# A context rounding moved one unit forward in ScalarE's program, and a softmax scale moved from the maxima to the query copy

## The chip, the cores and the metric

One core of one Trainium2 chip runs the whole program. The metric is the device time of one execution in microseconds (us). The engines are TensorE (PE), VectorE (DVE), ScalarE (ACT), GpSimd (POOL) and SyncE (SP), which here only issues DMAs; PEld is TensorE's weight load.

## The reference

A cross attention over a context and then a SwitchHead attention, each with a layer norm ahead and a residual sum behind. Sizes: B = 16 sequences of S = 112 tokens, D = 256; the context has 375 tokens; the first attention has 16 heads of 16, the second 8 heads of 128 with 8 experts, 2 of them chosen.

```python
# cross attention: tau[b], delta[b, key]
scores = einsum('bhqd,bhkd->bhqk', q, k) * tau + delta
x = x + softmax(scores / sqrt(16)) @ v @ Wo.T + bo
# SwitchHead attention on n = layernorm(x)
q = einsum('bsd,hpd->bhsp', n, q_w);  k = einsum('bsd,hpd->bhsp', n, k_w)
v = einsum('bshep,bshe->bhsp', einsum('bsd,hedp->bshep', n, v_w), gate_v)
att = softmax(einsum('bhqp,bhkp->bhqk', q, k) * 128 ** -0.5)
ctx = einsum('bhqk,bhkp->bqhp', att, v)
x = x + einsum('bshep,hepd->bsd', ctx[:, :, :, None] * gate_o[..., None], o_w)
```

## The kernel before

Three blocks run one after the other: `cross_block` (0 to about 387 us of the span), `attend_block` (to about 893 us) and `output_block`. In each, every engine has a program of its own in a fixed order written out by hand, and semaphores tie them. Products that need more than TensorE's fast format are made of a high part, rounded by ScalarE or GpSimd, and a low part, which is what the rounding left.

**The cross attention.** A step `b` has twelve units, `u` = 0 to 11. In each unit ScalarE takes the exponential of one tile of transposed scores of sequence `b` (`softmax`, L431), for which TensorE has made the product (`scores_t`, L727). Between them lies the preparation of later sequences. In TensorE's order: at unit 0 the transposition of the second half of the maxima (`max_transpose(b, 1)`, L716) and the first key projection of `b + 2` (`k_project`, L640); at unit 6 two thirds of the value projection of `b + 2` (`v_project`, also L640) and `max_transpose(b + 1, 0)`; at unit 8 the last third of `v_project` and `output_project(b - 1)`; at unit 10 the last `scores(b + 1, 7)`, from which VectorE takes the last maximum (L569). Then VectorE copies the four heads' maxima twice side by side (`v.tensor_copy(nmd[:, n], ...)`, L574, 16 elements a partition, SBUF to SBUF) for the transposition. The transposed maxima of the first half go out at unit 7 as two small DMAs (`first_maxima`, L366) into rows of `qst`, and `scores_t(b + 1, 0)` waits for these.

The context of sequence `b + 3` takes this way: ScalarE loads `cst` at unit 0, rounds it (`c_high`, L382), GpSimd takes the rest (`c_low`, L278), and TensorE reads both in `k_project(b + 3, 0)` at unit 0 of the next step. `c_high(b + 3)` waits for the DMA and, since `ch` is a single buffer, for the end of `v_project(b + 2, 2)`. GpSimd's order in a step is `q_low` (L288), `residual` (L294), `v_split` (L301 to L305), `inverse_root` (L282), `c_low` (L278), `inverse_root2` (L309).

**The values** (`unit`, L1289, and `unit_pair`, L1159) lie from about 390 to 722 us.

**The attention part** goes over eight pairs `p` of sequences. TensorE: `scores` of both sequences (L1319), then eight projections `project(p + 1, m)` of the next pair (L1306; m = 0 to 3 are queries, 4 to 7 keys), with `transposes` (L1328) and `context` (L1338) between them. Two PSUM banks take the projections by turns, so `project(p + 1, m)` waits for VectorE's copy of m - 2 (`qk_copy`, L1181). VectorE starts a pair with `maxima` for both sequences: four times a reduction out of PSUM (L1172) and a multiplication of its four numbers by the scale (L1175), and only then the copies. ScalarE takes 16 exponentials (L1052), which wait for the scaled maxima, between them the copies of the context (`context`, L1060), and at the pair's end the rounding of one head's output weights (`weight_high`, L111, 1 MB that a DMA brings). GpSimd divides by the sums (`normalise`, L981) and after that takes the low part of those weights (`o_low`, L985: 2048 elements a partition). `transposes(2p - 1)` waits for ScalarE's copies of `context(2p - 2)`. At p = 5 SyncE also issues the first loads of the output block.

**The output block** (L1508, L1486, L1502, L1547, L1548) combines the experts.

Of the kernel before, what the change touches and what calls it, by code (L numbers as in the profile page):

```python
# [18 lines left out]
ALU = mybir.AluOpType  # L19
# [3 lines left out]
B, S, D = 16, 112, 256  # L23
# [4 lines left out]
H, E, P = 8, 8, 128  # L28
# [92 lines left out]
def cross_block(nc, t, dr):  # L121
# [5 lines left out]
    with ExitStack() as ctx:  # L127
        def sb(name, shape, dt=F32):
            return ctx.enter_context(nc.sbuf_tensor("a_" + name, shape, dt))
# [28 lines left out]
        nm = sb("nm", [S, 2, 2, QUAD]); nmd = sb("nmd", [S, 2, 2, 2, QUAD])  # L158
# [9 lines left out]
        PS = ctx.enter_context(nc.psum_tensor("ps1", [128, 8, 512], F32))  # L168
# [16 lines left out]
        def has(b):  # L185
            return 0 <= b < B
# [158 lines left out]
        def _(act):  # L345
            a = nc.scalar

            def load_ctx(b):
                act.wait_ge(s["c_lo"], b)
                act.dma_start(cst[:], dr["ctxT"][b]).then_inc(s["ctx_in"], 16)  # L350

            def load_x(b):
                act.wait_ge(s["xn"], b)
                act.dma_start(xin[:], dr["x"][b]).then_inc(s["x_in"], 16)

            def load_residual(b):
                if b:
                    act.wait_ge(s["x2"], b)
                    act.wait_ge(s["x1_out"], 16 * b)
                act.dma_start(xb[:], dr["x"][b]).then_inc(s["xb_in"], 16)  # L360
# [12 lines left out]
            def load_values(b):  # L373
                if b >= 2:
                    act.wait_ge(s["v_hi"], b - 1)
                act.dma_start(t["v_full"][:, :, b * VCH:b * VCH + VCH], dr["vw"][:, :, b * VCH:b * VCH + VCH]).then_inc(s[f"vst_in{b % 2}"], 16)
# [7 lines left out]
            def x_copy(b):  # L384
                act.wait_ge(s["xT"], b + 1)
                if b:
                    act.wait_ge(s["qp"], b)
                a.copy(xt[:], tbank).then_inc(s["xt"], 1)

            def k_high(b, m):  # L390
                if b:
                    act.wait_ge(s[f"k_in{m}"], 64 * b)
                act.wait_ge(s["kp"], KD * b + m + 1)
                a.activation(kh[:, m], PS[:, 6, 0:SKP], ACT.Identity, bias=bk[:, m:m + 1]).then_inc(s["k_hi"], 1)

            def q_high(b):
                act.wait_ge(s["qf"], 2 * b + 2)
                if b:
                    act.wait_ge(s["q_in"], 96 * b)
                a.copy(qh[:], qf[:]).then_inc(s["q_hi"], 1)  # L400

            def max_high(b, n):
                act.wait_ge(s["mT"], 2 * b + n + 1)
                if 2 * b + n:
                    act.wait_ge(s["m_lo"], 2 * b + n)
                a.copy(mr[:], PS[0:4 * QUAD, 4, KD * S + n * S:KD * S + n * S + S]).then_inc(s["m_hi"], 1)

            def weighted_copy(b):
                act.wait_ge(s["pv"], 2 * b + 2)
                if b:  # L410
                    act.wait_ge(s["oT"], b)
                a.copy(od[:], PS[:, 5, 0:4 * S]).then_inc(s["od"], 1)
# [7 lines left out]
            def x2_high(b):  # L420
                act.wait_ge(s["x2T"], b + 1)
                if b:
                    act.wait_ge(s["x2_out"], 16 * b)
                a.copy(x2s[:, 0], tbank).then_inc(s["x2_hi"], 1)

            def softmax(b, u):
                act.wait_ge(s["st_sc"], UN * b + u + 1)
                n = UN * b + u
                if n >= RING:
                    act.wait_ge(s["pv"], (n - RING) // (UN // 2) + 1)  # L430
                a.activation(pf[n % RING][:], PS[0:KC, 2 + n % 2, 0:4 * S], ACT.Exp).then_inc(s["p"], 1)  # L431

            def step(b):
                for u in range(UN):
                    if has(b):
                        softmax(b, u)
                    if u == 0 and has(b):
                        max_high(b, 1)
                    if u == 0 and has(b + 3):
                        load_ctx(b + 3)  # L440
                        load_x(b + 3)
                    if u == 0 and has(b + 2):
                        k_high(b + 2, 0)
                    if u == 1 and has(b + 1):
                        load_values(b + 1)
                    if u == 1 and has(b + 2):
                        x_copy(b + 2)
                    if u == 2 and has(b - 1):
                        load_residual(b - 1)
                    if u == 2 and has(b - 1):  # L450
                        weighted_copy(b - 1)
                    if u == 4 and has(b + 2):
                        q_high(b + 2)
                        k_high(b + 2, 1)
                    if u == 4 and has(b - 2):
                        x2_high(b - 2)
                    if u == 6 and has(b + 1):
                        max_high(b + 1, 0)
                    if u == 7 and has(b + 1):
                        first_maxima(b + 1)  # L460
                    if u == 7 and has(b - 1):
                        attention_copy(b - 1)
                    if u == 9 and has(b + 3):
                        c_high(b + 3)
                    if u == 11 and has(b - 1):
                        store_x1(b - 1)
# [11 lines left out]
            for b in range(-2, B + 2):  # L478
                step(b)
# [341 lines left out]
def attend_block(nc, t, dr):  # L821

    with ExitStack() as ctx:
        def sb(name, shape, dt=F32):
            return ctx.enter_context(nc.sbuf_tensor("b_" + name, shape, dt))

        scale = float(P) ** -0.5
# [11 lines left out]
        ea = sb("ea", [128, G, E]); eb = sb("eb", [128, G, E]); oh1 = sb("oh1", [128, G, E])  # L839
        gate = sb("gate", [128, G, E]); gate_o = sb("gate_o", [128, G, E])  # L840
        gm, gr, rank, route = t["gm"], t["gr"], t["rank"], t["route"]
        nm, nms, den, rden = t["nm"], t["nms"], t["den"], t["rden"]
        x2r, acc, sel_hi, sel_lo, sel_full = t["x2r"], t["acc"], t["sel_hi"], t["sel_lo"], t["sel_full"]
        qk, att, attT, cs, vb, ow = t["qk"], t["att"], t["attT"], t["cs"], t["vb"], t["ow"]
        PS = ctx.enter_context(nc.psum_tensor("ps2", [128, 8, 512], F32))
        s = {n: ctx.enter_context(nc.semaphore("b_" + n)) for n in (
            "late_in0", "late_in1", "late_in2", "late_hi", "late_lo", "route_in", "qkw_hi", "qkw_lo", "sel_hi", "sel_lo", "rank",
            "x2a_in0", "x2a_in1", "lgp", "lg", "ex", "gs", "gate", "gate_o", "gTp", "gT", "gT_out",
            "qkp", "qk", "scp", "nm", "nms", "exp", "rden", "att", "attTp", "attT",
            "vp", "v0", "acc", "v_sum", "v_out0", "v_out1", "vb_in0", "vb_in1", "cxp", "cs", "c_out")}  # L850
        block = ctx.enter_context(nc.Block())
        ident = t["ident"]
# [144 lines left out]
        def _(act):  # L997
# [47 lines left out]
                             scale=gate[:, H * (i - GROUPS[group(i)][0]) + h, e:e + 1]).then_inc(s["v0"], 1)  # L1045

            def exponentials(b, i):
                act.wait_ge(s["nms"], 2 * b + i + 1)
                if i == 0 and b >= 2:
                    act.wait_ge(s["attTp"], 2 * (b - 1))  # L1050
                for h in range(4 * i, 4 * i + 4):
                    a.activation(att[b % 2][:, h], PS[0:S, 2 + 2 * (b % 2) + i, (h % 4) * S:(h % 4 + 1) * S], ACT.Exp,  # L1052
                                 bias=nms[:, b % 2, h:h + 1], scale=scale, accum_out=den[:, b % 2, h:h + 1]).then_inc(s["exp"], 1)

            def context(b):
                for i in range(2):
# [38 lines left out]
        def _(dve):  # L1095
            v = nc.vector
# [70 lines left out]
            def maxima(b):  # L1167
                for i in range(2):
                    dve.wait_ge(s["scp"], 2 * b + i + 1)
                    if i == 0 and b >= 2:  # L1170
                        dve.wait_ge(s["exp"], H * (b - 1))
                    v.tensor_reduce(nm[:, b % 2, 4 * i:4 * i + 4], PS[0:S, 2 + 2 * (b % 2) + i, 0:4 * S].rearrange("p (m s) -> p m s", m=4),  # L1172
                                    AX.X, ALU.max, negate=True).then_inc(s["nm"], 1)
                    dve.wait_ge(s["nm"], 2 * b + i + 1)
                    v.tensor_scalar(nms[:, b % 2, 4 * i:4 * i + 4], nm[:, b % 2, 4 * i:4 * i + 4], scale, None, ALU.mult).then_inc(s["nms"], 1)  # L1175

            def qk_copy(p, m):
                dve.wait_ge(s["qkp"], NQ * p + m + 1)
                if p and m == 0:
                    dve.wait_ge(s["scp"], 4 * p)  # L1180
                v.tensor_copy(qk[:, 2 * m:2 * m + 2], PS[:, m % 2, 0:4 * S].rearrange("p (m j s) -> p m j s", m=2, j=2)).then_inc(s["qk"], 1)  # L1181

            def inverse(b):
                dve.wait_ge(s["exp"], H * b + H)
# [412 lines left out]
def build(nc, dr):  # L1597
    with ExitStack() as ctx:
        t = {"ident": ctx.enter_context(nc.sbuf_tensor("ident", [128, 128], F32))}
# [39 lines left out]
        t["gr"] = kept("b_gr", [128, 3, GB * H])  # L1639
        t["rank"] = kept("b_rank", [128, E])  # L1640
        t["route"] = kept("b_route", [128, 1])
        for n in ("nm", "nms", "den", "rden"):
            t[n] = kept("b_" + n, [S, 2, H])
        t["ow"], = passing(nc, ("c_ow", [P, H * E, 2, D], F32R))
        t["ow_full"] = passing(nc, *((f"c_ow_full{h}", [P, E, 2, D], F32) for h in range(H)))
# [28 lines left out]
```

## Time and profile before

| | |
|---|---|
| median of 3 runs | 1237.0 us (1230.65 to 1239.38) |
| profiled execution, its own time | 1231.46 us |
| its span | 1229.6 us |
| TensorE busy, share of the span | 1110.4 us, 90% |
| VectorE | 916.3 us, 75% |
| ScalarE | 461.3 us, 38% |
| GpSimd | 194.0 us, 16% |

Busy time counts an engine as busy while an instruction runs on it, also while that instruction is held up after its start. A duration that is longer than that of others of the same form therefore has a wait in it that no idle row shows.

### The profile page before, as it was taken

To read this page: it belongs to the slowest core of one execution; us is meant where nothing else is said; L and a number is where in the kernel's file an instruction comes from. 1 tells how busy PE (TensorE), PEld (TensorE's weight loads), DVE (VectorE), ACT (ScalarE), POOL (GpSimd) and SP (SyncE) were. 2 spreads that over 40 slices of the span, in tenths; PEclk is the share of its full clock that TensorE was granted. 3 is DMA by queue.
4 is the path that set the end of the run, shared out by engine and by line. 5 is a ranking of instruction groups with operands and counts; after the bars stand their busy time and mean duration, and the time that the engine had idled before them with its cause. 6 is when DMAs were issued, how large, how long until landed. Compare 5 with 4: busy or idle time off the path is not lost. (4 is left out here: it accounts for less than half of the span.)

```text
span 1229.6 us, 21925 instructions
## 1 busy us (share of the span) xinstructions
PE 1110.4 (90%) x7682; PEld 946.9 (77%) x7682; DVE 916.3 (75%) x2016; ACT 461.3 (38%) x1128; POOL 194.0 (16%) x177
## 2 busy tenths in 40 slices
PE   3788888888876999999999999989879999999998
PEld 2577676777765777888888889989867888888887
DVE  4576767677744789798688766666479889889997
ACT  2144444445442323322222223443543334334443
POOL 5132323232321300000000003433311000000000
PEclk9699999999986999999999999999989999999999
DMA  5778878777726111100100124548485775775753
GB/s 120 132 122 147 126 148 138 147 122 148 115 59 197 66 50 35 50 27 28 55 18 18 54 81 126 147 133 236 136 263 173 231 240 179 230 241 188 234 189 111
DMA packets 169911, 161.63 MB, mean 131 GB/s; under 512 B 61132, under 2 KB 162208, under 8 KB 169824
## 3 DMA queue, kind: packets, MB, share of 16 engines
q1 hardware_dynamic: 156976, 143.97, 45.7%
q10 hardware_dynamic: 12848, 16.53, 5.2%
q8 instruction: 52, 0.85, 0.3%
q14 instruction: 35, 0.29, 0.1%
HBM read 113.71 MB, written 22.53 MB: 111 GB/s over the span
## 5 line engine op out<-in xcount | busy, mean ns | idle before, releaser
L1547 PE MATMUL ps<-c_ow,c_wh 128*128 (+1 forms) x896 | 318.9, 401 | 12.4 <-DVE c_wl L1502 12.3
L1548 PE MATMUL ps<-c_ow,c_wl 128*128 (+1 forms) x896 | 252.3, 282 | 0.0
L1159 DVE SCALAR_TENSOR_TENSOR b_acc<-ps,b_gate,b_acc 128x128 f32<-128x128 f32 x672 | 184.6, 342 | 55.1 <-ACT b_acc L1044 54.1
L1547 PEld LDWEIGHTS ps<-c_ow,c_wh 128*128 128x128 f32 x896 | 170.4, 190 | 55.4 <-issue 11.2
L1486 ACT CAST c_wh<-ps 128x512 fp32r<-128x512 f32 x224 | 131.5, 588 | 192.0 <-DVE ps L1508 152.5
L1289 PE MATMUL ps<-v_hi,b_x2r 128*128 128x512 f32 x560 | 184.3, 400 | 2.6 <-DVE b_acc L1159 2.6
L1548 PEld LDWEIGHTS ps<-c_ow,c_wl 128*128 128x128 f32 x896 | 170.9, 191 | 0.0
L1502 DVE TENSOR_TENSOR c_wl<-ps,c_wh 128x512 fp32r<-128x512 f32 x224 | 153.7, 687 | 19.7 <-ACT c_wh L1486 11.0
L1044 ACT ACTIVATE b_acc<-ps,b_gate 128x128 f32<-128x128 f32 x224 | 80.8, 370 | 231.3 <-PE ps L1289 205.4
L1508 DVE TENSOR_TENSOR ps<-c_cx,c_gb 128x512 f32<-128x512 f32 x224 | 154.1, 711 | 17.9 <-DMA c_gb<-gscr 12.2
L569 DVE TENSOR_REDUCE a_nm<-ps 112x2 f32<-112x750 f32 x128 | 119.6, 935 | 62.2 <-PE ps L702 62.1
L431 ACT ACTIVATE a_pf<-ps 125x448 f32<-125x448 f32 x192 | 101.3, 548 | 83.3 <-PE ps L727 82.5
L1289 PEld LDWEIGHTS ps<-v_hi,b_x2r 128*128 128x128 f32 x560 | 106.4, 190 | 29.0 <-DVE b_acc L1159 3.5
L1289 PE MATMUL ps<-v_lo,b_x2r 128*128 128x512 f32 x280 | 111.5, 398 | 0.0
L1289 PE MATMUL ps<-b_late_hi,b_x2r 128*128 128x512 f32 x336 | 110.6, 396 | 0.0
L727 PE MATMUL ps<-a_qst,a_kst 128*125 128x224 f32 x384 | 84.8, 311 | 21.2 <-DMA a_qst<-a_mx 11.0
L981 POOL TENSOR_TENSOR b_att<-b_att,b_rden 112x896 f32<-112x896 f32 x16 | 26.9, 1684 | 407.1 <-DVE b_rden L1187 407.1
L702 PE MATMUL ps<-a_kst,a_qst 114*112 114x376 f32 x256 | 74.0, 372 | 17.1 <-DVE a_nm L569 14.9
L1306 PE MATMUL ps<-b_x2a,b_qk_hi 128*128 128x224 f32 x512 | 88.6, 277 | 0.0
L727 PEld LDWEIGHTS ps<-a_qst,a_kst 128*125 128x125 f32 x384 | 60.3, 193 | 33.6 <-ACT a_pf L431 28.9
L1306 PE MATMUL ps<-b_x2a,b_qk_lo 128*128 128x224 f32 x256 | 72.9, 285 | 8.5 <-DVE b_qk L1181 8.5
L1306 PEld LDWEIGHTS ps<-b_x2a,b_qk_hi 128*128 128x128 f32 x512 | 78.8, 194 | 0.0
(155 smaller groups left out, 1668.9 us busy)
## 6 DMA issues: line engine op xcount, KB each, us to landing
c_gb<-gscr SPq DMA_DIRECT2D x56, 1024.0 KB, 5.1
a_kst<-a_kh SPq DMA_DIRECT2D x64, 188.0 KB
c_ow_full<-in_ow SPq DMA_DIRECT2D x8, 1024.0 KB, 7.3
vscr<-b_acc SPq DMA_DIRECT2D x14, 512.0 KB, 2.6
b_vb<-vscr SPq DMA_DIRECT2D x16, 448.0 KB, 4.3
cscr<-b_cs SPq DMA_DIRECT2D x32, 224.0 KB, 2.5
c_cx<-cscr SPq DMA_DIRECT2D x7, 1024.0 KB, 5.8
a_kst<-a_kl SPq DMA_DIRECT2D x32, 188.0 KB
```

Of the source, the lines that this page charges most:

```text
L431: a.activation(pf[n % RING][:], PS[0:KC, 2 + n % 2, 0:4 * S], ACT.Exp).then_inc(s["p"], 1)
L569: v.tensor_reduce(nm[:, n, :, g % QUAD], PS[0:S, 0:2, 0:SK], AX.X, ALU.max, negate=True).then_inc(s["mx"], 1)
L727: m = mm(PS[0:KC, 2 + n % 2, j * 2 * S:(j + 1) * 2 * S], kst[b % 3][:, i, KC * c:KC * c + KC], qst[b % 3][:, i], start=True, stop=True)
L1044: a.activation(acc[i % 2][:, half, h], PS[:, bank(i, n), 0:P], ACT.Copy, scale=gate[:, H * (i - GROUPS[group(i)][0]) + h, e:e + 1]).then_i ...
L1159: v.scalar_tensor_tensor(out=acc[i % 2][:, half, h], in0=PS[:, bank(i, n), k * P:(k + 1) * P], scalar=gate[:, H * (i - GROUPS[group(i)][0] ...
L1289: m = mm(PS[:, bank(i, n)], x2r[:, i % X2_RING, l, k], expert_columns(r, k, h, half * 512), start=(c == 0), stop=(c == 5))
L1306: ins = mm(PS[:, m % 2, 2 * j * S:2 * (j + 1) * S], l[:, k, c], x2a[p % 2][:, r, k], start=(n == 0), stop=(n == 5))
L1486: a.copy(wh[q][:], w[q]).then_inc(s["w_hi"], 1)
L1502: v.tensor_tensor(wl[q][:], w[q], wh[q][:].bitcast(F32), ALU.subtract).then_inc(s["w_lo"], 1)
L1508: v.tensor_tensor(w[q], spread(cx[slot][:, h], 1, 2), gb[odd][:, 2 * q:2 * q + 2], ALU.mult).then_inc(s["w"], 1)
L1547: mm(PS[:, 4 + 2 * slot + i], wh[q][:, e, r], ow[:, he], start=(first and e == 0), stop=False, skip_group_check=True)
L1548: m = mm(PS[:, 4 + 2 * slot + i, 0:D], wl[q][:, e, r], ow[:, he, 0], start=False, stop=False, skip_group_check=True)
```

## The change

In `cross_block`, ScalarE's `c_high(b + 3)` comes after the softmax of unit 8 in place of unit 9. In `attend_block`, the multiplication of the negated maxima by the scale on VectorE is dropped with its semaphore and its tensor; the copies of the four query projections multiply by the scale, and the exponentials take the maxima as they are, with no scale of their own. The copies of the key projections stay.

```diff
-                    if u == 9 and has(b + 3):
+                    if u == 8 and has(b + 3):
                         c_high(b + 3)
...
             def exponentials(b, i):
-                act.wait_ge(s["nms"], 2 * b + i + 1)
+                act.wait_ge(s["nm"], 2 * b + i + 1)
...
                     a.activation(att[b % 2][:, h], PS[0:S, 2 + 2 * (b % 2) + i, (h % 4) * S:(h % 4 + 1) * S], ACT.Exp,
-                                 bias=nms[:, b % 2, h:h + 1], scale=scale, accum_out=den[:, b % 2, h:h + 1]).then_inc(s["exp"], 1)
+                                 bias=nm[:, b % 2, h:h + 1], accum_out=den[:, b % 2, h:h + 1]).then_inc(s["exp"], 1)
...
                     v.tensor_reduce(nm[:, b % 2, 4 * i:4 * i + 4], PS[0:S, 2 + 2 * (b % 2) + i, 0:4 * S].rearrange("p (m s) -> p m s", m=4),
                                     AX.X, ALU.max, negate=True).then_inc(s["nm"], 1)
-                    dve.wait_ge(s["nm"], 2 * b + i + 1)
-                    v.tensor_scalar(nms[:, b % 2, 4 * i:4 * i + 4], nm[:, b % 2, 4 * i:4 * i + 4], scale, None, ALU.mult).then_inc(s["nms"], 1)
 
             def qk_copy(p, m):
...
-                v.tensor_copy(qk[:, 2 * m:2 * m + 2], PS[:, m % 2, 0:4 * S].rearrange("p (m j s) -> p m j s", m=2, j=2)).then_inc(s["qk"], 1)
+                projected = PS[:, m % 2, 0:4 * S].rearrange("p (m j s) -> p m j s", m=2, j=2)
+                if 2 * m < H:
+                    v.tensor_scalar(qk[:, 2 * m:2 * m + 2], projected, scale, None, ALU.mult).then_inc(s["qk"], 1)
+                else:
+                    v.tensor_copy(qk[:, 2 * m:2 * m + 2], projected).then_inc(s["qk"], 1)
```

## Rows read from the trace of the kernel before

**Rows 1.** Groups by line, VectorE: busy us, mean ns of one | idle before, releaser.

```profile
L1181 DVE COPY b_qk<-ps 128x448 f32<-128x448 f32 x64 | 39.4, 623 | 45.7 <-PE ps L1306 45.2 <-issue 0.3
...
L1175 DVE TENSOR_SCALAR b_nms<-b_nm 112x4 f32<-112x4 f32 x32 | 23.3, 729 | 1.1
...
L574 DVE COPY a_nmd<-a_nm 112x16 f32<-112x16 f32 x32 | 19.2, 601 | 3.2
```

**Rows 2.** Timeline of one step, 229 to 238 us: start, us, engine, line.

```profile
229.06 0.26 PE L716 MATMUL ps<-ident,a_nmd 112*16 112x112 f32 x1
...
233.27 0.28 PE L640 MATMUL ps<-a_wv_hi,a_ch 128*125 128x256 f32 x1
...
234.66 0.54 ACT L431 ACTIVATE a_pf<-ps 125x448 f32<-125x448 f32 x1 [1.57 <-PE ps L727]
235.10 0.81 ACT L382 CAST a_ch<-a_cst 128x752 fp32r<-128x752 f32 x1
...
235.99 1.77 POOL L278 TENSOR_TENSOR a_cl<-a_cst,a_ch 128x752 fp32r<-128x752 f32 x1 [4.80 <-ACT a_ch L382]
...
236.68 0.45 PE L727 MATMUL ps<-a_qst,a_kst 128*125 128x224 f32 x2 [0.95 <-DMA a_qst<-a_mx]
...
236.70 1.10 DVE L574 COPY a_nmd<-a_nm 112x16 f32<-112x16 f32 x1
...
237.85 0.27 PE L716 MATMUL ps<-ident,a_nmd 112*16 112x112 f32 x1 [0.72 <-DVE a_nmd L574]
```

**Rows 3.** Waits from 60 to 370 us: us in total, times, longest.

```profile
PE ps L716 <- DVE a_nmd L574: 8.5, 13, 1.0
...
PE ps L727 <- DMA a_qst<-a_mx: 8.5, 7, 1.9
```

**Rows 4.** Timeline, GpSimd and VectorE side by side at 227.5 us.

```profile
227.51 0.73 POOL L294 TENSOR_TENSOR a_xb<-a_xb,a_bo 112x256 f32<-112x256 f32 x1 [0.57 <-DMA a_xb<-in_x]
...
227.68 0.42 DVE L542 TENSOR_TENSOR a_af<-ps,a_rs 112x256 f32<-112x256 f32 x1
```

**Rows 5.** Two lines of VectorE: duration ns minimum, median, maximum.

```profile
L519 DVE TENSOR_SCALAR a_qf<-ps,a_bq,a_tau x32: 382/385/393, 20.7 to 328.9; 128x112 f32<-128x112 f32 x32
...
L1175 DVE TENSOR_SCALAR b_nms<-b_nm x32: 169/169/4449, 734.7 to 880.5; 112x4 f32<-112x4 f32 x32
```

**Rows 6.** Timeline, pair 4 of the attention part.

```profile
817.30 4.58 POOL L985 TENSOR_TENSOR c_ow<-c_ow_full,c_ow 128x2048 fp32r<-128x2048 f32 x1 [2.47 <-ACT c_ow L111]
...
817.68 4.22 DVE L1175 TENSOR_SCALAR b_nms<-b_nm 112x4 f32<-112x4 f32 x1
...
823.95 0.37 PE L1306 MATMUL ps<-b_x2a,b_qk_lo 128*128 128x224 f32 x1 [1.93 <-DVE b_qk L1181]
```

**Rows 7.** Windows from pair to pair (1 to 6), columns PE, PEld, DVE, ACT, POOL, clock, DMA.

```profile
750.57:770.59 20.02, 19.47 (x179) 19.10 (x177) 12.40 (x22) 8.47 (x36) 6.45 (x3) 1.00 0.60 166
770.59:793.20 22.61, 20.88 (x179) 20.66 (x178) 13.94 (x23) 8.95 (x38) 7.95 (x3) 0.92 0.57 150
793.20:816.24 23.04, 20.93 (x179) 20.67 (x178) 14.31 (x23) 8.79 (x38) 7.93 (x3) 0.93 0.52 146
816.24:837.73 21.49, 19.47 (x179) 19.10 (x177) 14.14 (x22) 10.77 (x40) 8.31 (x4) 1.00 0.55 157
837.73:858.52 20.79, 19.48 (x179) 19.11 (x177) 13.43 (x22) 7.00 (x35) 7.57 (x3) 1.00 0.94 267
858.52:877.52 19.00, 19.00 (x179) 19.00 (x178) 10.39 (x23) 10.10 (x39) 7.90 (x3) 1.00 0.37 110
```

**Rows 8.** Waits from 725 to 905 us, TensorE's on the query and key copies.

```profile
PE ps L1306 <- DVE b_qk L1181: 7.5, 5, 2.1
```

**Rows 9.** Timeline, pair 6: ScalarE's weights and context copies, TensorE's transposes.

```profile
860.33 1.91 ACT L111 CAST c_ow<-c_ow_full 128x2048 fp32r<-128x2048 f32 x1 [9.97 <-DMA c_ow_full<-in_ow]
862.15 0.95 ACT L1060 COPY b_cs<-ps 128x448 f32<-128x448 f32 x2
...
863.37 0.93 PE L1328 MATMUL ps<-ident,b_att 112*112 112x112 f32 x8
```

More of the change, by code:

```diff
@@ L841, in attend_block @@
         gm, gr, rank, route = t["gm"], t["gr"], t["rank"], t["route"]
-        nm, nms, den, rden = t["nm"], t["nms"], t["den"], t["rden"]
+        nm, den, rden = t["nm"], t["den"], t["rden"]
         x2r, acc, sel_hi, sel_lo, sel_full = t["x2r"], t["acc"], t["sel_hi"], t["sel_lo"], t["sel_full"]
@@ L848, in attend_block @@
             "x2a_in0", "x2a_in1", "lgp", "lg", "ex", "gs", "gate", "gate_o", "gTp", "gT", "gT_out",
-            "qkp", "qk", "scp", "nm", "nms", "exp", "rden", "att", "attTp", "attT",
+            "qkp", "qk", "scp", "nm", "exp", "rden", "att", "attTp", "attT",
             "vp", "v0", "acc", "v_sum", "v_out0", "v_out1", "vb_in0", "vb_in1", "cxp", "cs", "c_out")}
@@ L1641, in build @@
         t["route"] = kept("b_route", [128, 1])
-        for n in ("nm", "nms", "den", "rden"):
+        for n in ("nm", "den", "rden"):
             t[n] = kept("b_" + n, [S, 2, H])
```

## The prediction

> **What bounds the kernel now.** I read the page first: TensorE is busy for 90% of the span, so a gain has to come out of TensorE's gaps or out of stretches in which it runs slowly. Then I read the groups of VectorE by line, because both edits touch work beside it. The reader should compare a mean duration with the size of the operation. The copy L574 moves 16 elements and has a mean of 601 ns; the scaling L1175 writes 4 elements and has a mean of 729 ns; the copy L1181 moves 448 elements and takes 623 ns [rows 1]. The first two are too long for what they do, and the minimum and maximum of L1175 (169 and 4449 ns) say that it is now and then held up [rows 5]. Third, I laid the timelines of VectorE and GpSimd side by side, once for each stage.
>
> In the attention part the scaling started at 817.68 and ended at 821.90; GpSimd's weight subtraction L985 ran from 817.30 to 821.88 [rows 6]. In the cross attention the copy L574 started at 236.70 and ended at 237.80; GpSimd's `c_low` ran from 235.99 to 237.76 [rows 2]. Both operations of VectorE end with the one of GpSimd: both read and write SBUF and are held until GpSimd is through. That stall is the same thing in both stages, and each edit takes one side of it away. The Trainium skill says why, in "SBUF — State Buffer", section "SBUF: two separate sides": GpSimd and a VectorE operation in a two-port mode take a shared port pair as an exclusive lock for the whole instruction. By that rule, the trace agrees, with 4.22 us for a 4-element operation.
>
> Last, the waits, for who pays. In the cross attention TensorE's transposition of the maxima L716 waited 13 times for L574, 8.5 us [rows 3]. In the attention part TensorE waited 5 times for the copies that queue behind the held scaling, 7.5 us [rows 8]. There, the pair in which nothing was held took 19.00 us with TensorE busy for all of it; the five in which something was held took 20.02 to 23.04 us [rows 7]. Two of these also show a mean granted clock of 0.92 and 0.93, so some of their time is slow work after the gap and no idle time.
>
> **Edit 1, c_high one unit sooner.** Moved: one ScalarE instruction of 0.81 us; no DMA moves with it, and the two issues nearest to it in ScalarE's order (the first maxima at unit 7, the store of x1 at unit 11) keep their neighbours. At unit 8 it waits for the end of `v_project(b + 2, 2)`, whose last product starts at 233.27 and takes 0.28, so 233.55 [rows 2]. ScalarE has nothing to do then: it sat idle for 1.57 us until 234.66, when the softmax of unit 9 began. The rounding would run from about 233.6 to 234.4, inside that gap. Queued behind the wait on ScalarE are the softmaxes of units 9 to 11, and TensorE's `scores_t` of unit 11 waits for the first of them. The margin is 0.25 us, so I cost this at nothing; beyond that margin each step would pay the excess at most, up to 0.5 us, and part of it would vanish in TensorE's wait for the DMA of the maxima at the next unit 0 (0.95 us here [rows 2]).
>
> `c_low` follows 0.08 us after the rounding's end, so it moves from 235.99 to 237.76 back to about 234.5 to 236.26. The copy L574 starts at 236.70, set by the last maximum, and is then no longer held: it takes 0.18 us as its unheld half does (the mean of 601 ns over 32 is roughly that of 0.18 and 1.1), and ends at 236.88 in place of 237.80. What is late next is `scores_t` of the next unit 0, which starts when the DMA of the maxima lands, 236.68 here; TensorE takes up L716 about 0.29 us after the start of that product when nothing holds it (0.29 and 0.34 us in the two steps where that is so), which gives 236.97. So L716 moves from 237.85 to between 236.93 and 237.0. Measured from the other L716 of the step (229.06), it is 8.79 us now and 7.9 after. Here the DMA lands 7.62 us after that L716, in the other steps that I looked up 7.4 to 7.8; the gain of a step is therefore 0.70 to 0.92 us, and I take 0.84. `k_project` behind it needs the same `c_low`, which is early too. The contexts 3 to 15 are rounded this way, 13 steps; in the first TensorE waited for the DMA anyway (no gain), in the next for less (0.6). Sum: 11 x 0.84 + 0.6 = **9.8 us**. Low end: the 7.8 us that these 12 steps had idle ahead of L716 (8.5 [rows 3] without one later step that has no `c_low`, 0.7), and less if DMA takes it (below); high end 12 x 0.92 = 11.0.
>
> With `c_low` out of the way, GpSimd's next operation, a reciprocal root of one number a partition (0.55 us), comes to lie at 236.2 to 236.8, across the start of L574. The same section of the Trainium skill would have it take the lock as well, small as it is. L574 would then end at about 236.96 and not 236.88, under 0.1 us a step and 1 us in all; the sum goes without it.
>
> **Edit 2, the scale.** Removed: 32 scalings. Unheld, one is 0.17 us [rows 5]; 32 of them are 5.4 of the 23.3 us [rows 1], so 17.9 us were hold, in pairs 1 to 5. In pair 6 the subtraction comes after the maxima, since the weights that it needs were rounded only at 862.24 [rows 9]. After the edit the maxima are reductions out of PSUM alone, 0.62 us each, which end within their 0.62 us beside GpSimd's work now. Then TensorE finds its two PSUM banks free when it comes to the third projection, the gap goes, and the slow clock that followed it in pairs 2 and 3 goes too. I take 19.00 us for each of the pairs 1 to 5: 20.02 + 22.61 + 23.04 + 21.49 + 20.79 = 107.95, minus 95.00, is **12.95 us**. Low end: only the 7.5 us of TensorE's waits [rows 8].
>
> Added: the 32 query copies become multiplications by a constant out of PSUM. No row has that form. The copy of the same 448 elements takes 0.62 us [rows 1]; L519, a multiplication and an addition out of PSUM, takes 385 ns for 112 elements [rows 5], 0.11 us more than the copy's rate of 448 elements in 0.47 us and its 0.15 us start would give. So 0.62 to 0.73 us, near the copy. VectorE waits 0.7 us for TensorE ahead of a copy (45.2 us over 64 [rows 1]), so the copies of one projection have 0.62 + 0.71 = 1.33 us, and anything below that is hidden: nothing on the path. That is also the point from which it would cost. Out of PSUM, L519 was never held in 32 times (maximum 393 ns [rows 5]), so I don't expect a hold on the scaled copies. ScalarE's exponentials cost the same with or without a scale.
>
> Given back: the weights of head 5. In pair 5 the loads of the output block fill the DMA engines (share 0.94 [rows 7]) and the 1 MB of weights landed at 860.33, for which ScalarE waited 9.97 us; its context copies behind them ended at 863.10, and TensorE's transposes, which need them, began at 863.37 [rows 9]. That is 0.27 us of slack. A transfer that is bound by traffic does not come sooner because pair 5 is 1.79 us shorter, so I let TensorE wait about **1.5 us** here (0 to 1.8). In the last pair the four scalings lie on the chain to the exponentials, 0 to 0.7 us; I take 0.4.
>
> Edit 2: 12.95 - 1.5 + 0.4 = 11.9 us. Values and output blocks start after a block's end and their loads with them; they shift as a whole, at no gain.
>
> **The sum.** 9.8 + 11.9 = 21.7 us. From the profiled execution's 1231.46 us that is 1209.8. The three runs have their median 5.5 us above it. Some of such a difference may be slow clock behind a gap, of which the change removes some, so I don't carry all of it: 1237.0 - 21.7 = 1215.3, and I say 1214.
>
> **The rivals.**
> A. *The DMA takes over in the cross attention.* With the hold gone, `scores_t` of unit 0 waits for the maxima's rows alone; the DMA engines work for most of such a step, and TensorE waited for these rows 7 times, 8.5 us [rows 3]. If they do not move with the step, edit 1 gives 0 to 3 us. For it: the landing already is the nearest thing behind. Against it: the DMA engines are idle for a moment at each step's end, so no backlog is carried. Time: 1237 - 11.9 = 1225.
> B. *Only the idle time comes back in the attention part* (the slow clock has another cause, or ScalarE's wait for weights sets the pairs): 7.5 - 1.5 = 6.0 in place of 11.9, so 1237 - 15.8 = 1221. For it: ScalarE waits for weights at each pair's end. Against it: the weights are issued relative to the pair's own work.
> C. *The hold is wider than I read it* and catches what reads SBUF as second operand or scales on its way into SBUF. Place one: `c_low` at its new place lies beside L547 and the norm's statistics, which precede the last maximum; held to 236.3, they would push it and L574 to about 238.5, 0.7 us later than now, 12 times, +8. Place two: the scaled copies, held by the subtraction also in pair 6 (+3.5) and by the division of each pair (7 times up to 1 us), with no gain in pairs 1 to 5: +10. Time: 1255. It decides on whether such an operation ever runs its plain time beside GpSimd; L542, with one operand in PSUM and one in SBUF, took its 0.42 us under L294 [rows 4], so this is unlikely.
> D. *The move does not do what it says*: the rounding starts no sooner since its wait ends late, and the scaling's hold passes to another operation of VectorE. Time: 1237. The value projection's end, 1.5 us ahead of the present start, speaks against it.
>
> **How the numbers follow.** Forecast 0.66 (1206 to 1220), A 0.14, B 0.10, C 0.04, D 0.06. One per cent, 12.4 us, is about what a measurement of this kernel can tell from no change. Faster by more than that (below 1224.6): the forecast, B and half of A, 0.83. Same: half of A and D, 0.13. Slower: C, 0.04. The range goes from 1204, both high ends and most of the offset gone, to 1227, which takes in A and B and leaves out C and D.
>
> **What would show it.** Right: L574 with a maximum near 0.2 us in steps with a `c_low`, the two L716 of a step 7.9 us apart in place of 8.79, L382 directly behind the softmax of unit 8, pairs 1 to 5 at 19.0 to 19.3 us with a clock of 1.00, query copies of 0.62 to 0.73 us, and in pair 6 a new wait of TensorE's L1328 for ScalarE's L1060. Wrong: L574 still near 1 us (D), TensorE's L727 waiting longer for the maxima's DMA by what L716 gained (A), pairs above 20 us (B), L547, L549 or the scaled copies with long maxima (C).

## The result and the profile after

| | before | after |
|---|---|---|
| median | 1236.8 us of 4 runs (1230.65 to 1239.38) | 1206.82 us of 4 runs (1203.07 to 1208.31) |
| ratio | | 0.9733, 95% interval 0.9695 to 0.9771 |
| profiled execution, its time and span | 1231.46, 1229.6 us | 1208.0, 1206.2 us |

The kernel got faster by 33 us going by the ratio (28 to 38), by 30 going by the medians, and by 23.4 going by the two profiled executions. The forecast was 21.7 to 23 us. Its direction and both mechanisms held, but the ratio puts the time at 1204.0 (0.9733 of 1237.0 is 1203.97), just outside the low end of the range. So the question for the experiments is not only whether the holds were the cause, but also where the 7 to 10 us are that the two profiles don't show.

The groups of VectorE after the change, answering to [rows 1]:

```profile
L1183 DVE COPY b_qk<-ps 128x448 f32<-128x448 f32 x32 | 20.0, 625 | 20.3 <-PE ps L1308 20.3
L1181 DVE TENSOR_SCALAR b_qk<-ps 128x448 f32<-128x448 f32 x32 | 19.9, 624 | 30.3 <-PE ps L1308 30.3
L574 DVE COPY a_nmd<-a_nm 112x16 f32<-112x16 f32 x32 | 7.6, 238 | 3.2
```

The scaled query copies (L1181) cost what the plain ones cost (L1183), and the copy of the maxima fell from a mean of 601 ns to 238.

One step of the cross attention after, answering to [rows 2]:

```profile
223.85 0.26 PE L716 MATMUL ps<-ident,a_nmd 112*16 112x112 f32 x1
...
228.43 0.82 ACT L382 CAST a_ch<-a_cst 128x752 fp32r<-128x752 f32 x1 [0.54 <-PE ps L640]
...
229.32 1.78 POOL L278 TENSOR_TENSOR a_cl<-a_cst,a_ch 128x752 fp32r<-128x752 f32 x1 [2.38 <-ACT a_ch L382]
...
231.06 0.55 POOL L309 TENSOR_TENSOR a_rstd<-a_ve,a_half_pow 112x1 f32<-112x1 f32 x1
231.48 0.17 DVE L574 COPY a_nmd<-a_nm 112x16 f32<-112x16 f32 x1
...
231.59 0.45 PE L727 MATMUL ps<-a_qst,a_kst 128*125 128x224 f32 x2 [1.07 <-DMA a_qst<-a_mx]
231.88 0.26 PE L716 MATMUL ps<-ident,a_nmd 112*16 112x112 f32 x1
```

`c_low` ends at 231.10, 0.38 us before L574 starts, and L574 takes 0.17 us. The two L716 are 8.03 us apart in place of 8.79. What ends last now is the landing of the maxima's rows, 7.74 us after the first L716. TensorE's wait for it, which was 8.5 us in 7 times [rows 3], grew to 15.9 us in 14:

```profile
PE ps L727 <- DMA a_qst<-a_mx: 15.9, 14, 1.6
```

The pairs of the attention part after, answering to [rows 7] (pairs 1, 3 and 6):

```profile
739.49:758.48 18.99, 18.99 (x179) 18.99 (x178) 9.84 (x18) 8.72 (x36) 6.51 (x4) 1.00 0.63 175
...
777.47:796.47 19.00, 19.00 (x179) 19.00 (x178) 9.85 (x18) 9.09 (x38) 7.95 (x3) 1.00 0.64 177
...
834.46:854.70 20.24, 19.17 (x179) 19.02 (x178) 9.94 (x18) 10.09 (x39) 7.88 (x3) 1.00 0.38 116
```

All of the pairs 1 to 5 take 18.99 or 19.00 us with TensorE busy throughout. TensorE's wait for the query and key copies, 7.5 us in 5 times before [rows 8], is 1.0 us, once, and outside these pairs. Pair 6 gives 1.2 us back, where the forecast placed it, as the timeline that answers to [rows 9] shows (L1330 is the line of the transposes here):

```profile
837.62 1.91 ACT L111 CAST c_ow<-c_ow_full 128x2048 fp32r<-128x2048 f32 x1 [11.33 <-DMA c_ow_full<-in_ow]
839.44 0.95 ACT L1060 COPY b_cs<-ps 128x448 f32<-128x448 f32 x2
...
840.53 0.95 PE L1330 MATMUL ps<-ident,b_att 112*112 112x112 f32 x8 [1.07 <-ACT b_cs L1060]
```

### The profile page after: what moved, and what is told of

It reads as the page before. It is cut to its first block and busy times, and to the rows that moved or that the text cites. A ratio compares the mean times of both kernels' runs of the same rounds, so it can differ in the third digit from the quotient of the medians.

```text
span 1206.2 us, 21893 instructions
## 1 busy us (share of the span) xinstructions
PE 1100.2 (91%) x7682; PEld 944.5 (78%) x7682; DVE 884.2 (73%) x1984; ACT 462.6 (38%) x1128; POOL 194.2 (16%) x177
## 5 line engine op out<-in xcount | busy, mean ns | idle before, releaser
L1291 PEld LDWEIGHTS ps<-b_late_hi,b_x2r 128*128 128x128 f32 x336 | 63.3, 188 | 15.9 <-DVE b_acc L1159 1.3
```

The source lines that it names most:

```text
L1291: m = mm(PS[:, bank(i, n)], x2r[:, i % X2_RING, l, k], expert_columns(r, k, h, half * 512), start=(c == 0), stop=(c == 5))
```

## The experiments

Ratios are to the kernel before, run beside them on the same chip (its medians there: 1239.1 to 1239.9 us). Code cuts leave out what is marked by dots and the lines that only set a semaphore, a tensor or a count.

### Each edit alone, and both kernels once more

Four kernels, to see whether the parts add up and how much one profile differs from the next.

```diff
 e1_context_only: the kernel before with
-                    if u == 9 and has(b + 3):
+                    if u == 8 and has(b + 3):
 e2_scale_only: the changed kernel with
-                    if u == 8 and has(b + 3):
+                    if u == 9 and has(b + 3):
```

> The kernel before with edit 1 alone (rounding of the context at unit 8). Theory H (a hold of VectorE's copy of the maxima by GpSimd's low part is what edit 1 takes away): the copy L574 at 0.17 to 0.19 us in the steps with a low part, cross attention 9.9 us shorter, attention part as before with its five held scalings; about 1227 us, ratio 0.992. Rival C (the saving comes from the attention part alone, and the cross attention's shorter time is given back later): ratio 1.000. Theory S for the part of the saving that the two profiles do not show (executions of the kernel before vary by how often TensorE's clock falls behind a gap): most of that part belongs to the attention part's gaps, so not here.

> The kernel before with edit 2 alone (queries scaled in their copy, no scaling of the maxima). Theory H: pairs 1 to 5 at 19.0 us each, pair 6 about 1.2 us longer than before, cross attention as before; 11.7 us by the profile, ratio 0.990 to 0.985. If theory S holds (clock falls behind the gaps), the median gains more than 11.7 us, up to 20, since none of the five gaps is left. Rival C: ratio about 0.98 and e1 at 1.000.

> The changed kernel once more. All theories: ratio 0.973 within 0.003; with H and additive parts the product of the ratios of e1 and e2. Theory S: pairs 1 to 5 at 19.0 us and a clock of 1.00 again in this second profile.

> The kernel before once more, for a second profile of it. All theories: ratio 1.000. Theory S: its pairs 1 to 5 again take 20 to 23 us, and which of them show a clock under 1.00 differs from the first profile (there pairs 2 and 3); its time is above or below 1231.5 us by about 1.9 us for each such pair more or fewer. Rival R (the clock has nothing to do with these gaps; the difference between executions lies in another stage): same pairs 2 and 3, other stages differ.

| | median us | ratio, 95% interval |
|---|---|---|
| e1, edit 1 alone | 1228.91 | 0.9913 (0.9880 to 0.9946) |
| e2, edit 2 alone | 1220.29 | 0.9835 (0.9801 to 0.9868) |
| e3, both | 1206.68 | 0.9742 (0.9713 to 0.9770) |
| e4, before | 1239.16 | 1.0008 (0.9980 to 1.0036) |

The parts multiply to 0.975, beside 0.974 for both in e3, so no interaction shows. Edit 1 is worth 10.8 us (7 to 15), as forecast (9.8). Edit 2 is worth 20 us (16 to 25), not 11.9. The second profile of the kernel before shows a part of why. Its pairs 3, 5 and 6, in the columns of [rows 7]:

```profile
790.38:815.05 24.67, 22.65 (x179) 22.28 (x178) 14.14 (x22) 10.00 (x40) 8.30 (x4) 0.86 0.50 137
...
835.84:858.37 22.53, 20.88 (x179) 20.66 (x178) 13.87 (x23) 7.39 (x36) 7.93 (x3) 0.92 0.88 255
858.37:881.42 23.05, 21.10 (x179) 20.73 (x178) 14.07 (x23) 10.31 (x39) 7.92 (x3) 0.93 0.29 83
```

Pair 6, which I had taken for the unheld one, is held in this execution: the weights were rounded 1.3 us earlier in the pair, and the subtraction caught the fourth scaling.

```profile
860.85 4.55 POOL L985 TENSOR_TENSOR c_ow<-c_ow_full,c_ow 128x2048 fp32r<-128x2048 f32 x1 [3.89 <-ACT c_ow L111]
861.38 4.04 DVE L1175 TENSOR_SCALAR b_nms<-b_nm 112x4 f32<-112x4 f32 x1
```

And the slow clock sits in other pairs than in the first profile: 3, 5 and 6, where the first had 2 and 3, which speaks against rival R (the same pairs again). A gap of about 2 us on TensorE is sometimes followed by a stretch at half the clock and sometimes not: in pair 2 a gap of 1.73 us was in the first profile and one of 1.82 us was not in the second. In the seven profiles with held scalings (before, e1, e4, e5, e6, e7, e11) the pairs 1 to 6 took 12.95, 18.9, 18.4, 16.8, 15.6, 18.4 and 12.3 us more than six times 19.0, with 1 to 3 slow pairs each; the mean is 16.2. In the six without (after, e2, e3, e9, e10, e12) it was 0.8 to 3.7, mean 1.8, all of it pair 6. That difference is 14.4 us where the one profile gave 12.95 - 1.5 = 11.45.

There is a second part, in a stage that I had passed over: the output block. VectorE's product L1508 waits there for a DMA (`c_gb`). Its group in the kernel before, in the changed one and in e10 (further down, where the hold is gone but the scalings stay):

```profile
L1508 DVE TENSOR_TENSOR ps<-c_cx,c_gb 128x512 f32<-128x512 f32 x224 | 154.1, 711 | 17.9 <-DMA c_gb<-gscr 12.2 <-PEq L823 5.5 <-issue 0.2
```

```profile
L1510 DVE TENSOR_TENSOR ps<-c_cx,c_gb 128x512 f32<-128x512 f32 x224 | 155.1, 715 | 16.1 <-DMA c_gb<-gscr 8.9 <-PEq L823 7.1
```

```profile
L1509 DVE TENSOR_TENSOR ps<-c_cx,c_gb 128x512 f32<-128x512 f32 x224 | 154.0, 710 | 21.1 <-DMA c_gb<-gscr 13.8 <-PEq L823 7.1 <-issue 0.2
```

That wait is 8.9 to 10.8 us in the five profiles that have edit 2 (after, e2, e3, e8, e9) and 11.9 to 13.8 in the nine that keep the scalings. From TensorE's first product of the block to the end of the span it is 325.8 to 328.4 us in the five and 330.4 to 334.1 us in the nine; leaving out e8, the means are 327.5 us and, in the seven held ones, 331.2 us. So edit 2 is worth another 3.8 us there, for which no experiment gives the cause: neither edit touches the block's own program, but edit 2 drops a tensor from SBUF, so tensors allocated behind it may lie elsewhere. That was not tested alone. From the end of pair 6 to that first product, on the other hand, the unheld kernels (after, e2, e3, e9) take 23.7 us in the mean and the seven held ones 22.3, with more slow clock in the last pair. Together the profiles give edit 2 about 14.4 + 3.8 - 1.4 = 16.8 us, inside the measured 16 to 25.

The clock can be read from every execution, profiled or not, since each has a mean granted clock. The time times (1 - clock) is roughly what an execution lost to a lower clock:

| mean of the runs | us | clock | time x (1 - clock) | time x clock |
|---|---|---|---|---|
| before, beside e1 to e4 (17) | 1239.2 | 0.968 | 39 | 1200 |
| e1, edit 1 alone (6) | 1228.3 | 0.972 | 35 | 1194 |
| e2, edit 2 alone (6) | 1218.5 | 0.971 | 35 | 1184 |
| e3, both (6) | 1208.0 | 0.973 | 33 | 1175 |
| after, the runs of the result (4) | 1206.3 | 0.976 | 30 | 1177 |

By this split both edits together take 23 to 25 us of work and waiting and another 6 to 9 us of slow clock. It is a rough one: over the 63 executions of the kernel before beside the experiments, a clock lower by 0.01 went with 8 us more and not with 12, and the mean loss of the six runs of e3 is known only to about 6 us. Theory S (the missing part is slow clock behind gaps) is thus supported and not shown: the clock is higher without the gaps, but only the pairs' part of it can be placed behind a gap that was removed. Whether edit 1 has a share of it, 4 us in the table, lies within that noise.

What is left is the choice of the executions. The seven profiled executions with held scalings lay 3 us under the medians of their kernels on average, the six without lay 2 us over. Two profiles therefore show less of the saving than the medians do; in which stage these 5 us lie, no trace shows.

### Is it the hold, or the operation that was dropped?

A rival that e1 and e2 can't exclude: the saving is the scaling itself with its semaphore, or ScalarE's freed queue. These kernels keep every operation and change only its form.

```diff
 e5_maxima_copy_by_pointer: the kernel before with
-                    v.tensor_copy(nmd[:, n], spread(nm[:, n], 2, 2)).then_inc(s["mxd"], 1)
+                    v.tensor_scalar(nmd[:, n], spread(nm[:, n], 2, 2), ones[0:S, :], None, ALU.mult).then_inc(s["mxd"], 1)
 e6_scaling_by_pointer: the kernel before with
-                    v.tensor_scalar(nms[...], nm[...], scale, None, ALU.mult)
+                    v.tensor_scalar(nms[...], nm[...], t["factor"][0:S, 0:1], None, ALU.mult)
 e7_scaling_two_tensors: the kernel before with
-                    v.tensor_scalar(nms[...], nm[...], scale, None, ALU.mult)
+                    v.tensor_tensor(nms[...], nm[...], t["factor"][0:S, 0:4], ALU.mult)
```

> The kernel before, with the copy of the maxima L574 written as a multiplication by a one that each partition reads from SBUF (a pointer scalar, the form that L498 has); c_high stays at unit 9. Theory H (the saving of edit 1 is the hold, and the hold meets only operations that run in the fast two-port form): L574 at 0.2 us beside GpSimd's low part and the saving of edit 1 in full, ratio 0.991. Rival N (what helped was the earlier low part for the key projection, or the freed ScalarE): no saving, 1.000. Rival W (the hold meets every SBUF to SBUF operation): L574 still at 1.1 us, 1.000. [...]

> The kernel before, with the scaling of the maxima L1175 taking its factor from SBUF (a pointer scalar) and not as a constant; all 32 scalings and their waits stay. Theory H: no scaling over 0.3 us, pairs 1 to 5 at 19.0 us, ratio 0.984 as with edit 2 alone. Rival N (the operations and semaphores that edit 2 drops cost the time): no saving, 1.000. Rival W: scalings still up to 4.5 us, 1.000.

> The kernel before, with the scaling of the maxima as a product of two tensors in SBUF (the factor four times a partition). Theory H with a hold on the shared port: an operation with two SBUF inputs needs the second port as well, so it is held as before, up to 4.5 us; ratio 1.000. If only the fast single-input form is held: ratio 0.984. The Trainium skill, SBUF - State Buffer, section SBUF: two separate sides, says that two SBUF inputs are held against a GpSimd operation that reads SBUF.

The ratios are 0.9999 (0.9969 to 1.0030), 1.0026 (1.0003 to 1.0049) and 1.0005 (0.9978 to 1.0032). The savings that theory H expected of e5 and e6 did not come, and rival W holds for these forms: I had believed that a pointer scalar (a factor that each partition reads from SBUF) keeps an operation out of the hold, and it does not. The group of the copy in e5, then the subtraction and the scaling beside it in e6 and in e7:

```profile
L575 DVE TENSOR_SCALAR a_nmd<-a_nm,a_ones 112x16 f32<-112x16 f32 x32 | 20.0, 626 | 3.3
```

```profile
773.22 4.57 POOL L985 TENSOR_TENSOR c_ow<-c_ow_full,c_ow 128x2048 fp32r<-128x2048 f32 x1 [1.79 <-ACT c_ow L111]
773.50 4.32 DVE L1175 TENSOR_SCALAR b_nms<-b_nm,b_factor 112x4 f32<-112x4 f32 x1
```

```profile
771.86 4.57 POOL L985 TENSOR_TENSOR c_ow<-c_ow_full,c_ow 128x2048 fp32r<-128x2048 f32 x1 [1.69 <-ACT c_ow L111]
772.23 4.22 DVE L1175 TENSOR_TENSOR b_nms<-b_nm,b_factor 112x4 f32<-112x4 f32 x1
```

In e6 and e7 the scaling ends within 0.03 us of GpSimd's operation. These three don't yet refute the rival N, since none of them removed the hold. The next ones remove it, by another source. In e10 the maxima of the attention part go to free columns of PSUM and the scaling reads them there; in e11 `nm`, which the copy L574 reads, lies in PSUM, and two scores of a step wait for the copy:

```diff
 e10_scaling_out_of_psum: the kernel before with
+                    nm4 = PS[0:S, 2 + 2 * (b % 2) + i, 448:452]
-                    v.tensor_reduce(nm[:, b % 2, 4 * i:4 * i + 4], PS[0:S, ...
+                    v.tensor_reduce(nm4, PS[0:S, ...
-                    v.tensor_scalar(nms[...], nm[:, b % 2, 4 * i:4 * i + 4], scale, None, ALU.mult)
+                    v.tensor_scalar(nms[...], nm4, scale, None, ALU.mult)
 e11_maxima_copy_out_of_psum: the kernel before with
+        nm = PS[0:S, 0, 448:464].rearrange("p (n a i) -> p n a i", n=2, a=2)
+                if (8 * b + g) and g % QUAD == 0:
+                    pe.wait_ge(s["mxd"], 2 * b + g // QUAD)
 e12_both_out_of_psum: the edits of e10 and e11 together
```

> The kernel before; the reduction L1172 writes its four maxima into free columns of the scores' PSUM bank, and the scaling L1175 reads them there; all 32 scalings, their waits and semaphores stay, c_high at unit 9. Theory H (the saving of edit 2 is the hold, and PSUM as the source keeps an operation out of it): scalings at 0.2 to 0.3 us with none over 1 us, pairs 1 to 5 at 19.0 us, ratio 0.984. Rival N (the dropped operations and semaphores are the saving): ratio 1.000 with pairs of 20 to 24 us. Rival W' (a write to SBUF is enough to be held): scalings of up to 4.5 us, 1.000.

> The kernel before; the maxima of the cross attention L569 go to free columns of a PSUM bank and the copy L574 reads them there; c_high stays at unit 9; two scores of a step wait for the copy, since the bank is shared. Theory H: L574 at about 0.2 us beside GpSimd's low part. Then the key projection is next: it needs that low part, which still ends where it did, so TensorE's wait moves from L716 to L640 and the saving is 0 to 2 us of 9.9, ratio 0.998 to 1.000: moving c_high serves both at once. Rival K (the hold alone was what edit 1 took away, the low part had slack of its own): ratio 0.992.

> Both of these at once on the kernel before. Theory H: the sum of the two, ratio 0.982 to 0.984, and 0.974 only if rival K holds.

e10 takes 1225.89 us, ratio 0.9895 (0.9855 to 0.9934), with all 32 scalings and waits in place. GpSimd's subtraction and a scaling that starts 0.9 us into it, in e10:

```profile
789.74 4.57 POOL L985 TENSOR_TENSOR c_ow<-c_ow_full,c_ow 128x2048 fp32r<-128x2048 f32 x1 [1.96 <-ACT c_ow L111]
...
790.64 0.16 DVE L1176 TENSOR_SCALAR b_nms<-ps 112x4 f32<-112x4 f32 x1
```

No scaling takes over 0.164 us, and pairs 1 to 5 take 18.99 or 19.00 us. So the hold was the cost in these pairs, and the dropped operation cost nothing beside it there: N and W' fall. But the saving is 13 us (8 to 18), less than the 0.984 that theory H expected and less than e2's 20. The ratio of e10 to e2 is 1.006 (1.001 to 1.011, worked out from the two intervals), so ending the hold is not all that edit 2 does. The output block has room for that: it takes 334.1 us here and 330.7 us in e12, as in the kernels before, and 326.9 us in e2. What the scalings themselves cost in the last pair is not resolved: pair 6 and the pair behind it vary between profiles by more than such a cost.

e11 takes 1236.35 us, ratio 0.9984 (0.9956 to 1.0011), and e12 1217.86 us, 0.9842 (0.9805 to 0.9880), 1.010 times the 0.9742 of e3, in which `c_low` is early as well. In e11 the copy takes 0.17 us in every step, beside `c_low` or not, and yet the steps with a `c_low` take 20.56 us in place of 20.64. TensorE now waits for the low part itself, one operation later (L641 is the key projection there, L279 `c_low`):

```profile
217.38 1.78 POOL L279 TENSOR_TENSOR a_cl<-a_cst,a_ch 128x752 fp32r<-128x752 f32 x1 [5.41 <-ACT a_ch L383]
218.09 0.17 DVE L575 COPY a_nmd<-ps 112x16 f32<-112x16 f32 x1
...
219.21 0.44 PE L641 MATMUL ps<-a_ch,a_wk_lo 128*128 128x376 f32 x1 [0.42 <-POOL a_cl L279]
```

Rival K falls. In the cross attention two waits lay on top of each other, for L574 and for `c_low`. The one for `c_low` stands in no row of waits of these steps of the kernel before, since `c_low` ended 0.04 us ahead of L574 (237.76 and 237.80 us [rows 2]). Moving `c_high` serves both.

### What is next in each stage

```diff
 e8_weights_first: the changed kernel with
                 if p == 5:
+                    load_weights(sp, dr, t, 5)
                     sp.wait_ge(s["c_out"], 32 * 9)
...
-                if p < O_EARLY:
+                if p < O_EARLY - 1:
                     load_weights(sp, dr, t, p)
 e9_less_traffic: the changed kernel with
-                for j, part in enumerate((kh, kl, kh)):
+                for j, part in enumerate((kh, kl)):
```

> The changed kernel, with the weights of head 5 issued ahead of the output block's first loads at p = 5. Theory B' (pair 6 is long since ScalarE's context copies queue behind the rounding of weights that land late): pair 6 at 19.0 us with no wait of TensorE for L1060, 1.2 to 3.7 us less than the changed kernel (ratio to before 0.971 to 0.973 where the changed kernel has 0.974). Rival: the output block's own loads land later by as much and the start of that block gives it back, 0.974.

> The changed kernel without the third group of key rows (one of four DMAs of each key stack, 188 KB, twice a step; the product of the keys' high part with the queries' low part is left out of the scores). Theory A' (with the hold gone, the step of the cross attention is set by the landing of the first maxima's rows, 7.6 us after their transposition, and that by traffic): they land sooner, the two L716 of a step lie under 7.9 us apart, and the cross attention gets shorter by 0.2 to 1 us a step, until TensorE's own work or L574 is next; 3 to 12 us in all. Rival: the landing is a fixed latency, 7.6 us stays and the kernel takes the changed kernel's time.

e8 takes 1205.67 us, ratio 0.9748 (0.9715 to 0.9780). Its pair 6:

```profile
833.85:852.84 18.99, 18.99 (x179) 18.99 (x177) 9.84 (x18) 8.59 (x38) 6.45 (x3) 1.00 0.38 107
```

The 1.2 us of pair 6 are gone in the profile, as theory B' had it, but not in the time, of which it expected 0.971 to 0.973: no time can tell this kernel from the changed one (0.9742 in e3). There is thus no version here that computes the same and beats the changed kernel.

e9, which leaves one of the products out of the scores, takes 1193.4 us, ratio 0.9636 (0.9590 to 0.9682), 13 us less than the changed kernel. Its waits from 60 to 350 us, of TensorE for the maxima's rows:

```profile
PE ps L727 <- DMA a_qst<-a_mx: 1.3, 2, 1.1
```

The wait of 15.9 us is down to 1.3, so the landing is set by traffic; the rival (fixed latency) falls. The step is 19.71 us in place of 19.82: L574 and so the last maximum is the next bound right behind. By the profiles about 7 us lie where the pipeline fills and drains: 2.3 ahead of the first step's L574, 2.8 in the first step (18.4 us to the second L574 in place of 21.2) and 2.1 in the last. The mean clock is also higher, 0.981 where the changed kernel has 0.973 to 0.976. I didn't take either apart further.

## Why the prediction was wrong in its size

**What bounds the kernel: right.** Both long operations were holds by GpSimd, shown by e10 and e11, which end the hold and keep the operation (a scaling of 0.16 us, a copy of 0.17 us beside GpSimd). The Trainium skill ("SBUF — State Buffer", section "SBUF: two separate sides") also counts VectorE operations with two SBUF inputs among the held ones, against a GpSimd operation that reads SBUF; the trace of e7 agrees, with 4.22 us.

**Edit 1: right.** 9.8 us forecast; from the first to the last L574 of the second halves the profile went from 310.1 to 300.2 us. A step lost 0.82 us, where I took 0.84 (the two L716 of the step shown are 8.03 us apart, where I took 7.9). `c_high` found its place in ScalarE's gap (it waited 0.54 us there), and the rows' DMA is next, as said. GpSimd's reciprocal root now lies across the start of L574 (231.06 to 231.61 us, and L574 starts at 231.48), and L574 still takes 0.17 us. That is not what the forecast drew from the Trainium skill's rule of the exclusive lock for this small operation; the measurement decides, and the up to 0.1 us a step did not come.

**Edit 2, what was added: right.** The scaled copies take 0.62 us and hide.

**Edit 2, what was given back: right.** 1.5 us forecast for pair 6, 1.2 in the profile after, 0.8 to 3.7 in the six profiles.

**Edit 2, the term of 11.9 us: mis-sized, and this is the step that failed.** It measured 20 us (16 to 25). Two of its parts were wrong. The 12.95 us were the excess of pairs 1 to 5 in one execution, with pair 6 taken as a pair that is never held and with the slow clock where it happened to fall. Over seven executions the excess of pairs 1 to 6 is 12.3 to 18.9 us, mean 16.2; less what comes back in pair 6, the pairs give 14.4 us where the sum had 11.45. The profile I worked from was one of the two mildest. And the output block was put at nothing ("they shift as a whole, at no gain"); it got 3.8 us shorter with edit 2, by a cause that stays open.

**The sum: too small for these reasons and one more.** I saw that the profiled execution lay 5.5 us under the median and named slow clock behind gaps as a cause, and then I carried only 1.3 us of it over. With both stages at their measured size and edit 1 at its 10 us, the profiles give 10 + 16.8 = 27 us, and the 5 us by which the profiled executions lay under the medians with the holds and over them without make 32, against 28 to 38 measured. That last step is bookkeeping and no cause: the clock suggests 6 to 9 us less of slow clock, part of which is already in the pairs. The low end of the range had the same fault: it stretched the terms of one profile and knew nothing of how these terms vary from run to run.

**The rivals.** A was half there: TensorE's wait for the DMA grew to 15.9 us, but it took about 0.1 us of a step (19.82 us, and 19.71 in e9, where it is gone). B, C and D did not happen. C's point of decision is settled by L1181, L1172 and L547 beside GpSimd at their plain times (0.62, 0.62 and 0.42 us).

**What stays open.** Why the slow clock comes after some gaps of 2 us and not after others; why the output block is shorter with edit 2; and what the scalings themselves cost in the last pair.

## What to carry to other kernels

Compare the mean of each VectorE operation with its smallest. Where, as here, a four-element operation has a mean of 0.7 us and a smallest of 0.17, it is being held, and the GpSimd operation that ends with it is the holder. Three remedies worked here: take PSUM as its source, fold it into an operation that reads PSUM, or move GpSimd's work. The three other forms of the same SBUF to SBUF operation that were tried helped nothing. Before a saving is read from one profile, ask whether this execution is milder than the median, and take a second profile: this one and the next differed by 5.5 us in six pairs. And compare the stages that the change does not touch as well; here one of them moved by 3.8 us.

## What the runs showed of the hardware

- A VectorE operation from SBUF to SBUF of 4 elements a partition was held up to 4.5 us by a GpSimd operation of 4.57 us: as a multiplication by a constant, by a factor from SBUF, and as a product of two tensors. With PSUM as its source it took 0.16 us beside the same GpSimd operation.
- PSUM as the target alone did not keep an operation out: L1508, a product of two SBUF tensors that writes PSUM and takes 0.69 us, took 2.37 and 3.51 us in the kernel before where GpSimd's subtraction L1471 of 4.6 us lay beside it.
- A GpSimd operation of one number a partition (0.55 us) that lay across the start of the 16-element copy did not lengthen it (0.17 us).
- After gaps of 1.2 to 2.2 us of TensorE in the pairs (30 in the seven profiles with held scalings) the granted clock over the pair was 0.86 to 0.93 in 17 and 1.00 in the others, also at the same place of the same program in two executions.
